# A normalised 3x3 convolution with a low-rank part, one image a core: the filter loaded and scaled ahead of the image, two-pass group moments, the first unit's products in group order, and two low parts rounded later

## The edit

The filter is loaded ahead of both chunks of the image. The bound for its scale is taken from the squares of the filter as loaded and of the two low-rank factors, no longer from the merged filter, in one small matmul; the low-rank factors lie in `common` now, so that `w_hi` is free. The moments lose the shift by a first mean and take the groups' mean and the groups' variance in two passes of `group_sums`. ScalarE takes all of quarter 2 of chunk 1 (1600 columns for 1200). In unit 0 the low filter's products follow group by group. `lo_w(2)` and `lo_w(3)` come ahead of unit 1's row transforms, and `round_lo(1, 0)` ahead of the second half of chunk 1's. Tiles, constants and two memsets that follow from this are left out of the diff here, as are the removed lines of the moments, which stand in the kernel above.

```diff
@@ -31,9 +31,9 @@
 LORA_B = TAPS * TAPS * CH
-W_NORM_BANK = 2
-WARM_BANK, WARM_PRODUCTS, WARM_COLS = 3, 8, 256
+NORM_BANK, NORM_COL = 4, CH
+WARM_BANK, WARM_PRODUCTS, WARM_COLS = 3, 14, 256
 EARLY_BANK, EARLY_PRODUCTS = 7, 16
@@ -84,10 +84,10 @@
 ACT_QUARTERS = (0, 2)
-ACT_COLS = ((QUARTER, QUARTER), (QUARTER, QUARTER - PIECE))
+ACT_COLS = ((QUARTER, QUARTER), (QUARTER, QUARTER))
 DVE_PIECES = [[(q, piece) for q in range(QUARTERS) for piece in range(PIECES)
                if q not in ACT_QUARTERS or piece * PIECE >= ACT_COLS[c][ACT_QUARTERS.index(q)]] for c in range(NC)]
-CONSTS = 3 + NC * len(ACT_QUARTERS)
+CONSTS = 5 + NC * len(ACT_QUARTERS)
 RECORDS = [len(ACT_QUARTERS) + 2 * len(DVE_PIECES[c]) for c in range(NC)]
...
@@ -302,10 +306,10 @@
                          ).then_inc(lora_loaded, 16)
-            load_x(0)
             for c in range(NC):
                 load_w(c)
-            load_x(1)
+            for c in range(NC):
+                load_x(c)
             def store(half, c):
...
@@ -378,13 +384,18 @@
                                      bias=record[:, 1:2], accum_out=record[:, 2:3]).then_inc(rec_ready, 1)
+            def lora_square_sum(n, t0, t1):
+                nc.scalar.activation(lora_junk[:, t0 * CH:t1 * CH], lora[0:RANK, t0 * CH:t1 * CH], ACT.Square,
+                                     accum_out=squares[0:RANK, 2 * NC + n:2 * NC + n + 1]).then_inc(squares_ready, 1)
             def w_square_sum(c, part):
                 (t0, t1), at = W_PARTS[part], 2 * c + part
-                act.wait_ge(merged, MERGES * c + (MERGES if part else 3))
+                act.wait_ge(w_loaded[c][part], 16)
                 nc.scalar.activation(w_junk[:, (9 * c + t0) * CH:(9 * c + t1) * CH],
                                      w_full[:, c, t0:t1, :].rearrange("p t n -> p (t n)"), ACT.Square,
-                                     accum_out=w_squares[:, at:at + 1]).then_inc(squares_ready, 1)
+                                     accum_out=squares[:, at:at + 1]).then_inc(squares_ready, 1)
             def take_root(c):
@@ -447,24 +458,27 @@
             act.wait_ge(tables_ready, len(MEAN_SHARES) + NJ + 2 * TILE_ROWS)
+            act.wait_ge(lora_loaded, 3 * 16)
+            lora_square_sum(0, 0, TAPS * TAPS)
+            lora_square_sum(1, TAPS * TAPS, TAPS * TAPS + 1)
+            for c in range(NC):
+                for part in range(2):
+                    w_square_sum(c, part)
+            act.wait_ge(w_scale_ready, 1)
+            for n in range(2):
+                round_w(n)
             take_stats(0, 0)
             take_stats(0, 1)
-            take_root(0)
-            centre(0, 0, 1)
-            for part in range(2):
-                w_square_sum(0, part)
+            round_w(2)
+            take_stats(1, 0, lambda: take_root(0))
             act.wait_ge(scale_ready, 1)
             round_first_hi(0)
-            for part in range(2):
-                w_square_sum(1, part)
-            act.wait_ge(w_scale_ready, 1)
-            for n in range(FOLDED):
-                round_w(n)
+            centre(0, 0, 1)
+            take_stats(1, 1, lambda: round_hi(0, 0, 1))
+            round_w(3)
             nc.scalar.activation(evac_scale[:], evac_table[:], ACT.Identity, scale=w_power[:]).then_inc(evac_ready, 1)
-            take_stats(1, 0, lambda: round_hi(0, 0, 1))
-            take_stats(1, 1)
             centre(1, 0, 0)
@@ -517,8 +531,7 @@
                 part, delta = merge_part(n)
-                if n % MERGES in (0, 3):
-                    dve.wait_ge(w_loaded[n // MERGES][n % MERGES // 3], 16)
+                dve.wait_ge(squares_ready, 2 + 2 * (n // MERGES) + (2 if n % MERGES >= 3 else 1))
                 dve.wait_ge(delta_ready, n + 1)
@@ -552,58 +565,39 @@
                                        quarter(c, q)[:, piece * PIECE:(piece + 1) * PIECE]).then_inc(pieces_ready, 1)
...
+            def group_sums(rows, sums):
+                settle()
+                small_step(nc.vector.transpose(turned[:], rows))
+                settle()
                 small_step(nc.vector.tensor_reduce(grouped[:], turned[:].rearrange("p (g n) -> p g n", n=GROUP),
                                                    AX_X, ALU.add))
...
+                settle()
                 small_step(nc.vector.tensor_copy(spread[:].rearrange("p (g n) -> p g n", n=GROUP),
                                                  grouped[:, :, None].to_broadcast([P, 4, GROUP])))
...
                 settle()
...
+                small_step(nc.vector.transpose(sums, spread[:]))
+                settle()
             def take_moments(c):
                 dve.wait_ge(rec_ready, len(ACT_QUARTERS) * (c + 1))
                 dve.wait_ge(pieces_ready, sum(len(pieces) for pieces in DVE_PIECES[:c + 1]))
                 at = slice(c, c + 1)
...
+                small_step(nc.vector.bn_aggr(turn_in[:, 0:2], stats[:, c, 0:RECORDS[c]].rearrange("p n k -> p (n k)")))
+                group_sums(turn_in[:], turn_out[:])
+                nc.vector.tensor_scalar(neg_mean[:, at], turn_out[:, 0:1], -1.0 / GROUP, None, ALU.mult
+                                        ).then_inc(mean_ready, 1)
+                small_step(nc.vector.tensor_scalar(var_part[:, at], turn_out[:, 1:2], 0.0, GROUP * EPS,
+                                                   ALU.max, ALU.add))
+                dve.wait_ge(mean_ready, c + 1)
+                small_step(nc.vector.tensor_tensor(deviation[:, at], turn_in[:, 0:1], neg_mean[:, at], ALU.add))
                 settle()
...
+                small_step(nc.vector.tensor_tensor(dev_in[:, 0:1], deviation[:, at], deviation[:, at], ALU.mult))
+                group_sums(dev_in[:], dev_out[:])
+                nc.vector.tensor_scalar(var[:, at], dev_out[:, 0:1], var_part[:, at], 1.0 / GROUP, ALU.add, ALU.mult
+                                        ).then_inc(var_ready, 1)
             def take_scale(c, *between):
@@ -634,14 +628,23 @@
                 dve.wait_ge(norm2_ready, 1)
-                nc.vector.tensor_scalar(w_bound[:], ps[:, W_NORM_BANK, 0:1], TINY, None, ALU.add
+                norms = ps[:, NORM_BANK, NORM_COL:NORM_COL + 2 * NC + 2]
+                nc.vector.tensor_reduce(w_sum[:], norms[:, 0:2 * NC], AX_X, ALU.add).then_inc(scale_step, 1)
+                nc.vector.tensor_scalar(lora_sq[:], norms[:, 2 * NC:2 * NC + 1], 2.0 * LORA_SCALE ** 2, None, ALU.mult
                                         ).then_inc(scale_step, 1)
-                dve.wait_ge(scale_step, 1)
+                dve.wait_ge(scale_step, 2)
+                nc.vector.scalar_tensor_tensor(out=lora_bound[:], in0=norms[:, 2 * NC + 1:2 * NC + 2],
+                                               scalar=lora_sq[:], in1=eps_tiny[:], op0=ALU.mult, op1=ALU.add
+                                               ).then_inc(scale_step, 1)
+                dve.wait_ge(scale_step, 3)
+                nc.vector.scalar_tensor_tensor(out=w_bound[:], in0=w_sum[:], scalar=2.0, in1=lora_bound[:],
+                                               op0=ALU.mult, op1=ALU.add).then_inc(scale_step, 1)
+                dve.wait_ge(scale_step, 4)
                 nc.vector.tensor_scalar(w_power[:].bitcast(U32), w_bound[:].bitcast(U32), EVEN_EXPONENT, 1,
                                         ALU.bitwise_and, ALU.logical_shift_right).then_inc(scale_step, 1)
-                dve.wait_ge(scale_step, 2)
+                dve.wait_ge(scale_step, 5)
                 nc.vector.reciprocal(w_inverse[:], w_power[:]).then_inc(scale_step, 1)
-                dve.wait_ge(scale_step, 3)
+                dve.wait_ge(scale_step, 6)
                 nc.vector.tensor_scalar(w_scale[:], w_inverse[:], W_SCALE / ROOT_SHIFT, None, ALU.mult
@@ -758,31 +761,29 @@
             dve.wait_ge(consts_ready, CONSTS)
-            take_pieces(0, range(PIECES))
-            take_shift(0, ())
+            for n in range(MERGES + 1):
+                merge(n)
+            take_w_scale()
+            merge(6)
+            lo_w(0)
+            merge(7)
+            take_pieces(0, range(2))
+            merge(8)
+            take_pieces(0, range(2, PIECES))
+            merge(9)
+            lo_w(1)
             take_pieces(0, range(PIECES, len(DVE_PIECES[0])))
             take_moments(0)
-            for n in range(3):
-                merge(n)
             take_scale(0, lambda: centre(0, 0, 0), lambda: start_transform(0, 0, 0, 0),
                        lambda: end_transform(0, 0, 0, 0))
-            for n in range(3, MERGES):
-                merge(n)
             start_transform(0, 0, 0, 1)
             end_transform(0, 0, 0, 1)
-            for n in range(MERGES, NC * MERGES):
-                merge(n)
-            take_w_scale()
+            round_lo(0, 0, 0)
+            take_pieces(1, range(2))
             start_transform(0, 0, 1)
-            round_lo(0, 0, 0)
             end_transform(0, 0, 1)
-            lo_w(0)
-            first_pieces = len(DVE_PIECES[1]) - PIECES
```

(84 more changed lines are left out.)

## The program it belongs to

```python
# x: (8, 256, 80, 80) f32; W0: (256, 256, 3, 3); lora_A: (8, 2304); lora_B: (256, 8)
def _L0_conv_ref(x, W0, lora_A, lora_B):
    base_out = _conv(x, W0)                       # 3x3, stride 1, padding 1
    low = _conv(x, lora_A.reshape(8, 256, 3, 3))
    delta = jnp.einsum('or,brhw->bohw', lora_B, low)
    return base_out + 2.0 * delta

def _gn(v, G=32, eps=1e-5):                       # 32 groups of 8 channels
    B_, C_, H_, W_ = v.shape
    g = v.reshape(B_, G, C_ // G, H_, W_)
    m = jnp.mean(g, axis=(2, 3, 4), keepdims=True)
    s = jnp.var(g, axis=(2, 3, 4), keepdims=True)
    return ((g - m) / jnp.sqrt(s + eps)).reshape(v.shape)

out = x + _L0_conv_ref(_gn(x), L0_conv_W0, L0_conv_lora_A, L0_conv_lora_B)
```

## Baseline

| | before |
|---|---|
| time, median of 3 (lowest to highest) | 196.83 us (196.69 to 196.95) |
| time of the profiled execution; its span on the slowest core | 196.65 us; 194.9 us |
| spans of the 8 cores | 192.8 to 194.9 us |
| PE, DVE, ACT busy in the span | 170.6, 166.5, 79.3 us |
| PE and DVE busy in 40:48 us | 8.00 and 7.57 us |
| PE and DVE busy in 56:64 us | 7.72 and 7.90 us |
| PE and DVE busy in 120:140 us | 18.86 and 19.86 us |
| granted clock in 32:40 us; in 40:48 us | 0.61; 1.00 |
| DMA rate in 16:24 us; in 24:32 us | 327; 325 GB/s |
| mean of one L897 matmul (f16, 395 to 400 columns) | 333 ns by the page's modelled ends |

### One profiled run, no edit

How to read it: one execution, slowest core, us unless ns; L and a number is a source line. 1 busy time by engine, 2 the same in 40 slices (tenths; PEclk the granted TensorE clock), 3 DMA queues, 4 the chain that set the end, 5 groups by cost and what they waited for, 6 DMA issues and landing times.

```text
span 194.9 us, 2332 instructions; the slowest of 8 cores (192.8 to 194.9 us)
## 1 busy us (share of the span) xinstructions
PE 170.6 (88%) x934; PEld 96.5 (50%) x934; DVE 166.5 (85%) x203; ACT 79.3 (41%) x86; POOL 2.9 (1%) x36
## 2 busy tenths in 40 slices
PE   6894344999899799999999999999799999999940
PEld 4340123455355455555555555555455555555640
DVE  0036995999999899999999979999979993999993
ACT  3066465998798345535383180000870111000000
POOL 4000000000000000000000000000000000000000
PEclk9755555599999999999999999999999999999996
DMA  2999998000000000000000000000000000029947
GB/s 54 252 271 338 323 324 293 8 3 0 0 2 0 3 0 0 0 3 0 0 0 0 3 0 0 2 3 0 0 0 0 3 0 0 0 85 381 370 192 321
DMA packets 2938, 15.76 MB, mean 81 GB/s; under 512 B 344, under 2 KB 352, under 8 KB 2528
## 3 DMA queue, kind: packets, MB, share of 16 engines
q1 hardware_dynamic: 2928, 15.62, 23.5%
HBM read 9.07 MB, written 6.55 MB: 80 GB/s over the span
## 4 chain that ended last, share of the span: by engine, by line
PE 37%; DVE 25%; issue 4%; ACT 2%; DVEq 0%
PE ps L897 37%; DVE xs L842 6%; DVE xs L745 6%; DVE common L679 3%; DVE xs L850 2%; DVE prod L734 2%; DVE prod L730 2%; DVE u L715 2%; DVE xs L757 2%; DVE t_rows L705 1%; ACT u L421 1%; ACT prod L443 1%; DVE t_rows L702 1%; ACT prod L441 0%; DVE w_lo L651 0%
## 5 line engine op out<-in xcount | busy, mean ns | idle before, releaser
L897 PE MATMUL ps<-u,w_hi 128*128 128x395 f16 (+3 forms) x588 | 104.2, 333 | 3.3 <-ACT prod L443 1.1
L897 PEld LDWEIGHTS ps<-u,w_hi 128*128 128x128 f16 x588 | 57.3, 99 | 46.4 <-issue 2.3
L897 PE MATMUL ps<-u,w_lo 128*128 128x395 f16 (+3 forms) x294 | 53.4, 330 | 0.0
L897 PEld LDWEIGHTS ps<-u,w_lo 128*128 128x128 f16 x294 | 28.6, 98 | 20.4 <-DVE w_lo L651 0.4
L443 ACT ACTIVATE prod<-ps,bias,evac_scale 128x800 f32<-128x800 f32 x16 | 15.6, 1013 | 33.4 <-DVE xs L745 20.4
L715 DVE SCALAR_TENSOR_TENSOR u<-t_rows,row_scale,u 128x1600 f16<-128x1600 f32 (+1 forms) x14 | 22.7, 1642 | 3.5 <-ACT u L421 3.5
L679 DVE SCALAR_TENSOR_TENSOR common<-xs 128x1600 f32<-128x1600 f32 (+2 forms) x16 | 22.4, 1402 | 0.0
L421 ACT ACTIVATE u<-t_rows,row_scale 128x1600 f16<-128x1600 f32 (+1 forms) x12 | 18.0, 1514 | 8.2 <-DVE t_rows L705 5.5
L868 PE MATMUL ps<-w_hi 16*128 16x512 f32 (+1 forms) x20 | 14.2, 883 | 6.9 <-DVE w_full L523 5.8
L552 DVE BATCH_NORM_STATS2 stats<-xs 128x6 f32<-128x400 f32 x17 | 8.7, 563 | 12.8 <-DMA xs<-x_dram 12.8
L745 DVE SCALAR_TENSOR_TENSOR xs<-prod,xs 128x800 f32<-128x800 f32 x18 | 16.7, 983 | 0.0
(11 more groups left out here) (69 smaller groups left out, 84.9 us busy)
## 6 DMA issues: line engine op xcount, KB each, us to landing
xs<-x_dram SPq DMA_DIRECT2D x6, 800.0 KB, 16.2
out_dram<-xs SPq DMA_DIRECT2D x3, 1600.0 KB, 6.0
xs<-x_dram SPq DMA_DIRECT2D x4, 400.0 KB, 17.4
w_full<-w0t_dram SPq DMA_DIRECT2D x2, 768.0 KB, 17.1
out_dram<-xs SPq DMA_DIRECT2D x1, 800.0 KB, 3.5
w_full<-w0t_dram SPq DMA_DIRECT2D x2, 384.0 KB, 17.3
out_dram<-xs SPq DMA_DIRECT2D x1, 480.0 KB, 3.1
out_dram<-xs SPq DMA_DIRECT2D x1, 320.0 KB, 2.7
```

What stands on the lines that cost most here:

```text
L897: return nc.tensor.matmul(plane(ps[:, bank_of(k, co) + bank, 0:(t1 - t0) * W])[:, :, o0:o1], w[:, ci, UNITS[s][1][k], kw, co * P:(co + 1) ...
```

## A guess before measuring

The prediction took VectorE's order of work to bound the kernel where the change acts: 0.5 us lost and 1.8 saved there, 1.3 net, of which TensorE can use 0.7, giving 196.2 us, range 194.3 to 198.5.

## On the chip

The kernel now needs 1.1% less time.

The changed kernel takes 194.43 us (median of four executions; 194.10 to 194.57 but for one of them) beside 196.76 us for the kernel before: ratio 0.989, 95% interval 0.987 to 0.991. It is 2.3 us faster. The kernel before has four executions here too; its 196.83 us above is the median of three of them.

A forecast was written before the change was run, and what follows sets the result against it.

The forecast's parts named there:

- VectorE's order of work bounds the stretch, not the load: Where the change acts: VectorE's order of work binds, not the load or TensorE; chunk 1's products wait for its moments and scale.
- the first products start about as before, 35.3 us: Chunk 0's first products: start at 35.3 us, for 35.14 before, though its moments move from 19.48 to 27 or 28.7.
- two passes of group sums take 3.1 us: Chunk 1's moments on VectorE: two passes of group sums take about 3.1 us, for 2.44 before.
- chunk 1's products start 0.5 us later, at 50.4: Chunk 1 on TensorE: moments counted at 44.4 us, for 44.53, then longer group sums, so products start at 50.4, 0.5 later.
- TensorE idles 3 us ahead of chunk 1: TensorE ahead of chunk 1's products: it idles, with a gap of 3 us in its work.
- The strongest way to the other side: Ahead of chunk 1: 3 us gap halves TensorE's clock, or chunk 0's statistics end 1.5 us late; 198.0 us; slower 0.32.
- `round_lo(1, 0)`, no longer behind a transform end of 1.8 us, removes the wait in unit 1: Unit 1's second pass: starts at about 64.1 us instead of 64.85, limited by TensorE itself; 1.8 us saved on VectorE.
- TensorE can use 0.7: Of the 1.3 us net on VectorE (0.5 lost, 1.8 saved), TensorE can use 0.7 us.
- the later stages keep their lengths: After unit 1's second pass starts: later stages keep their lengths, as VectorE waits for TensorE near 113 us.

## Afterwards

### Why the prediction was right or wrong

The main cause of the outcome is two waits that went. First, VectorE waited 2.2 us for the filter's bound, which was taken from the merged filter, and that wait lay on the way to chunk 1's moments and products. Taken out of the kernel before by itself, with 0.2 to 1.3 us of another wait in its place, it was worth 1.0 us by the ratio of the times (0.9947) and 1.35 us between the medians. Second, TensorE waited 1.13 us in unit 1 for a low part that stood on VectorE behind a transform end of 1.8 us. With only these two taken out of the kernel before (bound from the raw squares; `round_lo(1, 0)` moved ahead of that transform end) it took 194.11 us, beside 194.08 us for the whole change and 196.34 us for the kernel before on the same chip.

The prediction was 196.2 us, 0.3% faster, within 194.3 to 198.5. The time was 194.43 us, in the range but only 0.13 us above its lower end. It was faster, as forecast, but the gain was four times the forecast one, and 0.9 us of it came from an earlier start that the sum had as a later one. Step by step:

- That VectorE's order of work bounds the stretch, not the load: right. The bytes loaded ahead of chunk 1 are the same, and with the load order of before kept and the two edits above the time was the same as with the new one.
- That the first products start about as before, 35.3 us: near. 34.59 us on the slowest core, 35.14 before.
- That two passes of group sums take 3.1 us: right. From the start of chunk 1's moments at 43.12 us to 46.20, 3.08 us, for 2.44 before. That is 0.6 us more, but the shift by a first mean, which it replaces, took 1.0 us of VectorE in six instructions between 41.98 and 44.60 us, so this part of the change is not a loss on VectorE.
- That chunk 1's products start 0.5 us later, at 50.4: this is the step that failed. They started at 49.00 us, 0.89 earlier than before. The sum placed chunk 0's moments at 28.7 us (measured 27.96), 15.7 us from there to chunk 1's moments (measured 15.16), and 6.0 us from these to the products (measured 5.88): 0.74 + 0.54 + 0.12 = 1.4 us too late in all. It was a long chain of counted starts, whose inner terms it did not give, so which of them were too long stays open. It was never held against the 2.2 us that VectorE idled in the kernel before at 31.1 to 33.3 us, behind its merges, which the change takes away. With the bound from the raw squares as the only edit to the kernel before, the stretch from chunk 0's moments to chunk 1's fell from 25.0 us to 23.5 to 24.6 us over the eight cores, and the time to 194.92 us beside 196.27.
- That TensorE idles 3 us ahead of chunk 1: wrong. It idled 0.42 us on the slowest core, 1.5 us at most (cores 2 and 4), and on three cores the trace shows no wait there. A gap of 3 us between 35.3 and 50.4 us leaves chunk 0's 72 products 12.1 us, which is their time at the full clock (72 of 0.17 us). They took 14.0 us (34.59 to 48.58), because the first of them ran at half clock. The windows of the changed kernel, core 1 (stretch, length, busy time and count of PE, PEld, DVE, ACT, POOL, granted clock, DMA share, GB/s):

```profile
36.00:37.00 1.00, 1.00 (x5) 0.44 (x4) 1.00 (x3) 1.00 (x2) 0.00 (x0) 0.50 0.00 0
37.00:38.00 1.00, 1.00 (x5) 0.44 (x4) 1.00 (x2) 1.00 (x1) 0.00 (x0) 0.53 0.00 0
38.00:39.00 1.00, 1.00 (x8) 0.57 (x7) 0.96 (x2) 0.47 (x2) 0.00 (x0) 1.00 0.00 0
```

  0.50 is 1.2 GHz, 1.00 is 2.4 GHz. The strongest way to the other side, that a gap ahead of chunk 1 drops the clock, did not come: the clock stayed at 1.00 through 40 to 180 us, on cores 2 and 4 too, behind their gaps of 1.5 us. What a gap of 3 us does was not seen. The Trainium skill, in TensorE: Matmul & The Clock Gate, section What's actually happening, says that "the default state is throttled, and activity releases the throttle". Where the kernel had idled and then worked without a break, this core's trace agrees: 0.50 before 37 us, 1.00 from 38 us on.
- That `round_lo(1, 0)`, no longer behind a transform end of 1.8 us, removes the wait in unit 1: right. There were 2.31 us between the starts of unit 1's first and second pass for 1.02 us of products; now there is no idle between them. Put back alone in the changed kernel, the later place brought a wait of 1.28 us and 195.54 us. Its limit in the sum, "TensorE can use 0.7", was an outcome of the 0.5 us counted as lost ahead of it.
- That the later stages keep their lengths: right, 130.0 us from unit 1's second pass to the end of the span, for 130.05 before. The reason given, that VectorE waits there near 113 us, has all but gone: its wait at that place (for ScalarE, behind TensorE) was 1.11 us before and is 0.19 us now.

Net: forecast 0.5 us lost and 1.8 us saved on VectorE, of which TensorE could use 0.7 us, with unit 1's second pass at 64.1 us; measured 62.50 us. The 1.6 us between the two are the 1.4 us of chunk 1's start and some 0.2 us of unit 0's products.

### What to carry to other kernels

Before counting a new order from its start to its end, list the waits of the bottleneck engine in the old one and ask of each whether the change takes it away. Here one wait of 2.2 us on the busy engine was in no term of the sum, and taking it away, for a shorter one, was worth 1.0 to 1.35 us. A scale that only needs a bound can be taken from the data as loaded, so that it comes off the chain of what is computed from them. Of two instructions in line on the busy engine, the one whose result is wanted first goes first: here that alone held 1.1 to 1.3 us.

### What the runs showed of the hardware

- On the slowest cores, more warm-up products (products on a tile of zeros, issued ahead of the real ones) did not bring it up sooner. The kernel before issues 8 of them from 33.12 us and its clock is at 1.00 after 38.2 us; the changed one issues 14 from 29.62 us, then idles 1.8 us, and its clock is at 1.00 after 37.9 us. But on cores 2 and 4 of the changed kernel it was at 1.00 from 31.8 and 32.2 us on, and chunk 0's first 24 products took 4.23 us there for 5.86 on the slowest core. That won nothing: those cores then waited for chunk 1's data, as core 2's timeline shows.

```profile
34.02 4.23 PE L897 MATMUL ps<-u,w_hi 128*128 128x400 f16 x24 [1.92 <-ACT u L442]
...
48.44 4.52 PE L897 MATMUL ps<-u,w_hi 128*128 128x400 f16 x24 [1.49 <-ACT u L442]
```

- The recorded clock wants a look at the products beside it. On cores 0, 3, 5 and 6 of the changed kernel the trace gives 1.00 from 26 us on, but from 35 to 37 us 4 or 5 products lie in each microsecond, as on core 1 at 0.50, where cores 2 and 4 at 1.00 have 8.
- With the bound alone moved, the stretch on VectorE from chunk 0's moments to chunk 1's got shorter by 0.4 to 1.5 us, and TensorE then set chunk 1's start itself on five of eight cores: they show no wait there, with starts from 46.20 to 47.82 us. On these an earlier end on VectorE would have given nothing unless chunk 0's products had ended earlier as well. With both edits, on another chip, it was two of eight.
- In one profiled execution, of the kernel before with only `round_lo(1, 0)` moved ahead, four cores had a granted clock of 0.81, between its two levels of 1.2 and 2.4 GHz, from 44 to 59 us while the other four, with the same program, had 1.00. Their spans were 1.3 us longer (medians 194.0 and 192.7 us).
